# Layer 2's mask and maximum in one pass per head, and another order for the end of layer 3

### Which function is being tuned?

```python
def layer2(x, adjacency):                       # per graph, 8 heads
    scores = jnp.einsum('bhnd,bhmd->bhnm', q, k) / math.sqrt(D)
    scores = jnp.where(adjacency[:, None] == 0, -jnp.inf, scores)
    w = jax.nn.softmax(scores, axis=-1)
    out = jnp.einsum('bhnm,bhmd->bhnd', w, v)
    return out.transpose(0, 2, 1, 3).reshape(b, n, e) @ Wo.T + bo

def layer3(h, adj_mask):                        # per graph, 8 heads
    e = e1[:, :, :, None] + e2[:, :, None, :]
    e = jnp.where(adj_mask[:, None] == 0, -jnp.inf, e)
    e = jnp.where(e >= 0, e, 0.2 * e)
    attn = jax.nn.softmax(e, axis=-1)
    h_prime = jnp.einsum('bhij,bhjd->bhid', attn, Wh)
    return h_prime.transpose(0, 2, 1, 3).reshape(b, n, D_OUT)

x = _layernorm(x + layer2(x, adj))
x = _layernorm(x + layer3(x, adj))
```

### What was edited?

In layer 2 the one masked sum and the one reduction are replaced by eight instructions, one per head, which add the mask, write the sum and leave the row maximum; GpSimd subtracts the maximum instead of adding its negative. TensorE's next scores now wait for the maximum where they waited for the masked sum. In layer 3, from step 64 on, TensorE turns the next P before it multiplies the last one by the values, with two pairs of banks in turn (graphs 60 and 62 go to the first pair), and ScalarE takes the exponential before the small copy. From graph 57 on, the products with the values go to bank 6. Batch 14's residual sum goes from GpSimd to VectorE, two normalisations of batch 13 are put off to step 64, and batch 15 has a third set of statistics buffers.

```diff
+        def attend_bank(g):
+            return bank[7] if g < GRAPHS - 7 else bank[6]
+        def turned(g):
+            return pair[0] if g in (GRAPHS - 4, GRAPHS - 2) else pair[2]
...
# GpSimd, layer2: the maximum is subtracted (ALU.add -> ALU.subtract)
# GpSimd, layer3
                 if j == 0 and real(b - 2) and b - 2 < BATCHES - 1:
+                    if t == GRAPHS:
+                        norm_scale(3, b - 3, (b - 3) % 2, range(G))
+                        return
                     pool.wait_ge(sem("L3_on"), G * (b - 1))
...
                     norm_pow(pool, 3, b - 2, b % 2, b // 2)
-                    norm_scale(3, b - 2, b % 2, (0, 1))
+                    if t != GRAPHS - 1:
+                        norm_scale(3, b - 2, b % 2, (0, 1))
...
# ScalarE, layer3
-                    nc.scalar.copy(pT2[g % 2], pair[2]).then_inc(sem("L3_pT"), 1)
+                    nc.scalar.copy(pT2[g % 2], turned(g)).then_inc(sem("L3_pT"), 1)
+                if t >= GRAPHS:
+                    exp_of(t - 3)
...
+                if graph(g) and g != GRAPHS - 2:
+                    if g == GRAPHS - 1:
+                        heads_out(g - 1)
+                    heads_out(g)
+                if t < GRAPHS:
+                    exp_of(t - 3)
...
# VectorE, layer2
-                    need(dve, sem("L2_pT_mm"), t - 2)
-                    nc.vector.tensor_tensor(p, s, mask2[:, cols(t)].unsqueeze(1).unsqueeze(1).broadcast_to([128, 4, 2, N]), ALU.add)\
-                      .then_inc(sem("L2_masked"), 1)
...
-                    nc.vector.tensor_reduce(nmx2[t % 2][:], v3(P2[t % 3], HEADS), AX.X, ALU.max, negate=True)\
-                      .then_inc(sem("L2_max"), 1)
+                    need(dve, sem("L2_pT_mm"), t - 2)
+                    need(dve, sem("L2_less_max"), t - 1)
+                    for h in range(HEADS):
+                        last = nc.vector.tensor_tensor_reduce(P2[t % 3][:, cols(h)], bank[h // 2][:, cols(h % 2)], mask2[:, cols(t)],
+                                                              1.0, LOWEST, ALU.add, ALU.max, nmx2[t % 2][:, h:h + 1])
+                    last.then_inc(sem("L2_max"), 1)
...
# VectorE, layer3
+                if t == GRAPHS + 1:
+                    y = y_of(3, b - 2)
+                    dve.wait_ge(sem("L3_on"), G * (b - 1))
+                    nc.vector.tensor_tensor(y[:], y[:], x_of(b - 2), ALU.add).then_inc(sem("L3_y_done"), 1)
...
# TensorE, layer2
-                    need(pe, sem("L2_masked"), t)
+                    need(pe, sem("L2_max"), t)
...
# TensorE, layer3
+            def turn_over(g):
+                if not graph(g):
+                    return
+                pe.wait_ge(sem("L3_exp"), g + 1)
+                if g == GRAPHS - 4:
+                    pe.wait_ge(sem("L3_max"), GRAPHS - 1)
+                else:
+                    need_or(pe, sem("L3_pT"), g - 1 if g > GRAPHS - 4 else g, sem("L2_y_done"), BATCHES - 1)
+                for i in range(2):
+                    last = transposes(turned(g)[:, cols(i, W)], rows_of(g)[:, cols(i, W)], HQ)
+                last.then_inc(sem("L3_pT_mm"), 1)
...
+                if t >= GRAPHS:
+                    turn_over(t - 4)                # ahead of the products with the values
...
                     pe.wait_ge(sem("L3_pT"), g + 1)
-                    need(pe, sem("L3_on"), g)
+                    if g <= GRAPHS - 7:
+                        need(pe, sem("L3_on"), g)
+                    if g > GRAPHS - 7:
+                        pe.wait_ge(sem("L3_oT"), g)
...
                     pe.wait_ge(sem("L3_oT"), g + 1)
+                    if g >= GRAPHS - 7:
+                        pe.wait_ge(sem("L3_on"), g)
                     transposes(bank[7][:, 2 * N:4 * N], oT[g % 2], 2).then_inc(sem("L3_out_mm"), 1)
```

More of the change, by code:

```diff
@@ L178, in build @@
         yb = [sb(f"yb{s}", [128, W]) for s in range(4)]
-        bn = [sb(f"bn{s}", [128, G * 6]) for s in range(2)]
-        mv = [sb(f"mv{s}", [128, G * 3]) for s in range(2)]
-        ln = [sb(f"ln{s}", [128, 2 * G]) for s in range(2)]
+        bn = [sb(f"bn{s}", [128, G * 6]) for s in range(3)]
+        mv = [sb(f"mv{s}", [128, G * 3]) for s in range(3)]
+        ln = [sb(f"ln{s}", [128, 2 * G]) for s in range(3)]
         loopm = [sb(f"loopm{s}", [128, W]) for s in range(2)]
@@ L705, in layer2 @@
                     nc.gpsimd.tensor_tensor(v3(P2[t % 3], HEADS), v3(P2[t % 3], HEADS),
-                                            nmx2[t % 2][:].unsqueeze(2).broadcast_to([128, HEADS, N]), ALU.add)\
+                                            nmx2[t % 2][:].unsqueeze(2).broadcast_to([128, HEADS, N]), ALU.subtract)\
                       .then_inc(sem("L2_less_max"), 1)
@@ L723, in last_graphs @@
             def last_graphs(k, end):
-                b, s = BATCHES - 1, (BATCHES - 1) % 2
+                b, s = BATCHES - 1, 2
                 rstd = ln[s][:, G:2 * G]
@@ L966, in values_out, with heads_out, exp_of @@
                                v3(bank[6], G * HEADS)).then_inc(sem("L3_v"), 1)
+            def heads_out(g):
+                act.wait_ge(sem("L3_pv_mm"), g + 1)
+                need(act, sem("L3_out_mm"), g - 1)
+                nc.scalar.copy(oT[g % 2][:], attend_bank(g)[:, 0:2 * N]).then_inc(sem("L3_oT"), 1)
+            def exp_of(t):
+                if graph(t):
+                    act.wait_ge(sem("L3_less_max"), t + 1)
+                    p = rows_of(t)
+                    nc.scalar.activation(p, p, ACT.Exp).then_inc(sem("L3_exp"), 1)
             def layer3(t):
@@ L1010, in _ @@
         def _(dve):
-            for s in range(2):
+            for s in range(3):
                 nc.vector.memset(v3(mv[s][:], G)[:, :, 2:3], EPS)
@@ L1143, in layer2 @@
                 if graph(t):
-                    p = P2[t % 3].rearrange("p (s e n) -> p s e n", s=4, e=2)
-                    s = quad[:].rearrange("p (s e n) -> p s e n", s=4, e=4)[:, :, 0:2]
                     dve.wait_ge(sem("L2_s_mm"), t + 1)
                     need(dve, sem("L2_pT_mm"), t - 2)
-                    nc.vector.tensor_tensor(p, s, mask2[:, cols(t)].unsqueeze(1).unsqueeze(1).broadcast_to([128, 4, 2, N]), ALU.add)\
-                      .then_inc(sem("L2_masked"), 1)
+                    need(dve, sem("L2_less_max"), t - 1)
[3 more added lines that the diff above has]
+                    last.then_inc(sem("L2_max"), 1)
                 if t == GRAPHS - 2:
@@ L1153, in layer2 @@
                     stats_done(dve, 2, (b - 3) % 2)
-                if graph(t):
-                    dve.wait_ge(sem("L2_masked"), t + 1)
-                    need(dve, sem("L2_less_max"), t - 1)
-                    nc.vector.tensor_reduce(nmx2[t % 2][:], v3(P2[t % 3], HEADS), AX.X, ALU.max, negate=True)\
-                      .then_inc(sem("L2_max"), 1)
                 g = t - 4
@@ L1183, in last_graphs @@
             def last_graphs(k):
-                b, s = BATCHES - 1, (BATCHES - 1) % 2
+                b, s = BATCHES - 1, 2
                 y, m = y_of(3, b)[:, cols(k)], mv[s][:, 3 * k:3 * k + 3]
-                if k == 0:
-                    dve.wait_ge(sem("L3_norm_done"), BATCHES - 2)
                 dve.wait_ge(sem("L3_on"), GRAPHS - G + k + 1)
@@ L1357, in scores @@
                 if t < 2:
-                    pe.wait_ge(sem("L2_masked"), GRAPHS)
+                    pe.wait_ge(sem("L2_max"), GRAPHS)
                 need(pe, sem("L3_max"), t - 1)
@@ L1522, in layer3 @@
                     pe.wait_ge(sem("L3_pT"), g + 1)
-                    need(pe, sem("L3_on"), g)
+                    if g <= GRAPHS - 7:
+                        need(pe, sem("L3_on"), g)
+                    if g == GRAPHS - 7:
+                        pe.wait_ge(sem("L3_v"), BATCHES)
+                    if g > GRAPHS - 7:
+                        pe.wait_ge(sem("L3_oT"), g)
                     if g % G == 0:
@@ L1526, in layer3 @@
                     for h in range(HEADS):
-                        last = mm(bank[7][HP * (h % 4):HP * (h % 4) + HP, cols(h // 4)],
+                        last = mm(attend_bank(g)[HP * (h % 4):HP * (h % 4) + HP, cols(h // 4)],
                                   vx[g // G % 2][:, cols(HEADS * (g % G) + h, HP)], pT2[g % 2][:, cols(h)],
@@ L1530, in layer3 @@
                     last.then_inc(sem("L3_pv_mm"), 1)
[L1531 to L1536, removed]
+                if t < GRAPHS:
+                    turn_over(t - 4)
                 if graph(g):
                     pe.wait_ge(sem("L3_oT"), g + 1)
+                    if g >= GRAPHS - 7:
+                        pe.wait_ge(sem("L3_on"), g)
                     transposes(bank[7][:, 2 * N:4 * N], oT[g % 2], 2).then_inc(sem("L3_out_mm"), 1)
```

### What did one profiled run look like?

How to read it: one execution, slowest core, us unless ns; L and a number is a source line. 1 busy time by engine, 2 the same in 40 slices (tenths; PEclk the granted TensorE clock), 3 DMA queues, 4 the chain that set the end, 5 groups by cost and what they waited for, 6 DMA issues and landing times.

```text
span 674.3 us, 17570 instructions
## 1 busy us (share of the span) xinstructions
PE 624.2 (93%) x5965; PEld 458.1 (68%) x5994; DVE 567.4 (84%) x2452; ACT 523.3 (78%) x823; POOL 512.0 (76%) x542
## 2 busy tenths in 40 slices
PE   6999899999789999999999999889999999999984
PEld 4887677777456666666666667666676677676662
DVE  4999779998787888888888889778888888888884
ACT  3573688989678777777777776678998998998984
POOL 2677659999897787777767776568887778887786
PEclk9999999999899999999999999999999999999998
DMA  9910000000000040000000000000000001000011
GB/s 249 283 41 0 3 0 1 2 1 2 0 2 1 3 95 1 2 2 1 1 2 1 2 1 3 3 4 4 18 18 20 18 25 28 20 18 19 19 33 48
DMA packets 35925, 16.79 MB, mean 25 GB/s; under 512 B 8566, under 2 KB 35836, under 8 KB 35836
## 3 DMA queue, kind: packets, MB, share of 16 engines
q1 hardware_dynamic: 32368, 14.46, 8.4%
q10 hardware_dynamic: 3468, 1.20, 0.8%
HBM read 9.59 MB, written 4.19 MB: 20 GB/s over the span
## 4 chain that ended last, share of the span: by engine, by line
PE 64%; DVE 12%; ACT 10%; issue 7%; POOL 5%; ACTq 1%; DVEq 0%; POOLq 0%
PE pair L1243 20%; PE pair L1467 6%; PE pair L1527 5%; PE quad L1416 4%; ACT arena L973 4%; PE pair L1440 2%; PE pair L1434 2%; PE quad L1310 2%; PE pair L1403 2%; PE quad L1362 2%; PE pair L1387 2%; PE pair L1446 2%; PE quad L1319 2%; PE pair L1319 2%; PE quad L1296 2%
## 5 line engine op out<-in xcount | busy, mean ns | idle before, releaser
L705 POOL TENSOR_TENSOR arena<-arena,nmx 128x1024 f32<-128x1024 f32 x64 | 121.6, 1901 | 58.0 <-DVE nmx L1157 57.9
L1243 PE MATMUL pair<-identf,arena 128*128 128x128 f32 x880 | 121.8, 280 | 0.0
L571 POOL TENSOR_SCALAR X<-yb,ln 128x128 f32<-128x128 f32 x252 | 112.4, 458 | 5.1
L1243 PEld LDWEIGHTS pair<-identf,arena 128*128 128x128 f32 x880 | 94.3, 141 | 25.2 <-issue 25.0
L738 POOL TENSOR_TENSOR arena<-arena,nmx 128x1024 f32<-128x1024 f32 x38 | 72.1, 1897 | 31.4 <-DVE nmx L1131 31.4
L564 POOL TENSOR_TENSOR ln<-ln,neghalf 128x4 f32<-128x4 f32 x63 | 65.3, 1037 | 33.3 <-DVE ln L605 33.1
L920 ACT ACTIVATE arena<-quad 128x1024 f32<-128x1024 f32 x64 | 66.3, 1036 | 26.0 <-PE quad L1370 17.7
L1148 DVE TENSOR_TENSOR arena<-quad,mask 128x1024 f32<-128x1024 f32 x64 | 77.7, 1215 | 2.7 <-PE quad L1416 2.1
L1157 DVE TENSOR_REDUCE nmx<-arena 128x8 f32<-128x1024 f32 x64 | 78.0, 1220 | 1.7
L956 ACT ACTIVATE arena<-arena 128x1024 f32<-128x1024 f32 x64 | 68.1, 1064 | 2.1 <-POOL arena L705 2.1
L1131 DVE CUSTOM_DVE_ANT_0 arena<-quad,arena 128x128 f32<-128x128 f32 x304 | 66.9, 285 | 0.0
(11 more groups left out here) (214 smaller groups left out, 1496.3 us busy)
## 6 DMA issues: line engine op xcount, KB each, us to landing
X<-in_x SPq DMA_DIRECT2D x16, 256.0 KB, 5.5
arena<-in_adj SPq DMA_DIRECT2D x16, 256.0 KB, 5.7
out<-X SPq DMA_DIRECT2D x15, 256.0 KB, 2.4
mask<-sel SPq DMA_DIRECT2D x6, 256.0 KB
mask<-eT SPq DMA_DIRECT2D x48, 6.0 KB
out<-X SPq DMA_DIRECT2D x1, 192.0 KB, 2.1
nat_all<-in_L_gnn_W ACTq DMA_DIRECT2D x2, 64.0 KB, 5.2
w<-in_L_gnn_W ACTq DMA_DIRECT2D x2, 64.0 KB, 5.9
```

The costliest lines, as they stand in the source:

```text
L571: last = nc.gpsimd.tensor_scalar(x_of(b)[:, cols(g)], y_of(L, b)[:, cols(g)], ln[s][:, g:g + 1], ln[s][:, G + g:G + g + 1], ALU.add, ALU.mult)
L705: nc.gpsimd.tensor_tensor(v3(P2[t % 3], HEADS), v3(P2[t % 3], HEADS), nmx2[t % 2][:].unsqueeze(2).broadcast_to([128, HEADS, N]), ALU.add)\
L1243: last = nc.tensor.transpose(dst[:, cols(i)], src[:, cols(i)], identf[:])
```

### How fast was the old version?

| what | value |
|---|---|
| median of 3 runs | 676.14 us (675.87 to 676.25) |
| the profiled execution's own time | 676.01 us |
| its span | 674.3 us |
| TensorE (PE) busy | 624.2 us, 93% |
| VectorE (DVE) busy | 567.4 us, 84% |
| ScalarE (ACT) busy | 523.3 us, 78% |
| GpSimd (POOL) busy | 512.0 us, 76% |
| chain that ended last, by engine | PE 64%, DVE 12%, ACT 10%, issue 7%, POOL 5% |
| granted TensorE clock, mean | 0.995 |

### Did it help?

The edit hardly moved the run time (-0.38%).

The kernel takes 673.83 us after the change (median of 8 runs, 672.14 to 674.43), for 676.19 us before (8 runs, 675.87 to 676.53). The ratio is 0.9962, with a 95% interval of 0.9952 to 0.9973: 2.4 us or 0.38% faster. The profiled execution took 673.22 us, its span is 671.4 us.

The account below looks back on a forecast made before the run. The prediction took TensorE to set the pace in layer 2's steady state, with VectorE on the chain only at layer 2's end. Gains of 0.6 + 0.3 + 1.1 = 2.0 us gave 674.1 us, range 672.6 to 675.3 us.

Parts of the forecast that it names:

- No gain and no loss in layer 2's steady state: Layer 2's steady state: TensorE sets the pace; its new wait ends 1.1 us before it matters, so nothing changes.
- 0.6 us gained at the end of layer 2: End of layer 2: VectorE is on the chain with one mask and one reduction; fusing them gains 0.6 us.
- 0.3 us gained where layer 2's pipeline fills: Layer 2's start: filling the pipeline passes through the same mask and reduction work once; 0.3 us gained.
- 1.1 us gained in the drain: Layer 3's drain: two bank pairs save some 1.5 us over four graphs, a third taken back; 1.1 us left.
- The walk through the order: Layer 3's drain: ScalarE's own work and hand-overs to TensorE bound a graph at about 2.6 us.
- The strongest way to the slower side: Layer 2: pass doesn't overlap, takes 2.9 us, TensorE waits some 0.5 us per batch; near 682 us; slower-side chance 0.05.

Follow-up runs that it names:

- Layer 3's part alone: Whole change, but layer 2 keeps its separate mask and reduction as in the kernel before; 674.63 us, ratio 0.9979 to the kernel before.
- layer 2's part alone: Kernel before with only layer 2's fused mask-and-maximum pass, layer 3 left as it was; 675.47 us, ratio 0.9989 to the kernel before.

### Why was the prediction right in its sum and wrong in its terms?

The main cause of the measured outcome is the drain of layer 3. A second pair of banks for the turned P, together with the new order on TensorE and ScalarE, broke a closed loop. Before, ScalarE's big copy, the products with the values, the next turn and the next big copy followed one another, about 3.0 us a graph. After, the copies are 2.2 to 2.4 us apart and the last two 1.5 us, and the drain takes 15.45 us for 17.74 us. Layer 3's part alone took 674.63 us for 676.34 us before, with a drain of 15.46 us. With the new order but one pair of banks the kernel took 677.27 us and the drain 18.75 us; with two pairs but the old order it took 675.85 us and the drain 17.56 us. So it needs both. The remaining gain, 0.9 us by the median of a run with layer 2's fused pass alone, comes from where layer 2's pipeline fills. The loop of before, as its chain shows it (start us, us, what): big copy, products, turn, big copy:

```profile
663.78 1.01 ACT arena L973
...
664.83 0.64 PE pair L1527 x16
665.48 1.04 PE pair L1243 x8
...
666.54 1.02 ACT arena L973
```

The prediction was 674.1 us with a range of 672.6 to 675.3 us, and the measured 673.83 us lies inside. Its four steps fared as follows.

- **No gain and no loss in layer 2's steady state: right.** The fused pass was read off layer 3's rows as 1.76 us; it took 1.77 us. TensorE's next scores start 1.0 us after it, for an estimated 1.1 us. VectorE's busy time fell by 33.8 us, and the pace of the chain did not change: 202.7 us from the first group to the group at 406.53 (before, 204.56 to 407.31; after, 203.79 to 406.53).
- **0.6 us gained at the end of layer 2, since one mask and one reduction stand in the chain: wrong.** It lost 0.1 us: 6.55 us for 6.43 us between the same two points. The step took the two instructions off the path without asking what stood between them. VectorE's split of layer 3's first terms came right behind the mask, and the reduction after it. With the whole pass ahead of it (from 412.64 to about 414.4) the split begins 0.55 us later behind the reciprocal, and TensorE's transposes wait for it. Nor could the missing reduction give back its 1.22 us: TensorE's path to the copy that follows was close behind it (before, the last transposes ended at 417.59 and the copy began at 418.06). In all five kernels with the fused pass this stretch is 0.13 us longer than in the two without it.
- **0.3 us gained where layer 2's pipeline fills: the mechanism held, the size was too small.** The profile shows 0.73 us between layer 2's first scores and its steady state, and with layer 2's part alone the kernel took 675.47 us for 676.34 us. The chain of before has the mask and the reduction of the first two graphs whole there, though the prediction found VectorE on it only at the end of layer 2. VectorE began the work behind the first two at 174.01 us before and at 173.27 us after, 0.74 us sooner. The second graph's share does not show: the chain of after leaves VectorE there for TensorE's matmuls at a lower clock (the last section). The step took 0.58 us for one graph and then halved it. With an interval of 0.2 to 1.4 us this is the least sure of the sizes, and that the 0.74 us are what arrives at the steady state is read from one pair of traces, whose chains differ in between.
- **1.1 us gained in the drain, 1.5 us from closer copies less a third given back: the mechanism held, both sizes were off.** (A third off 1.5 us leaves 1.0 us.) The copies of graphs 59 to 63 gained 3.5 us (8.47 us for 11.98 us), and 1.2 us were given back, which leaves 2.3 us. The walk through the order expected 2.6 us a graph, held by ScalarE's whole work and hand-overs. The loop that formed is small copy, transposes, turn and products, 2.38 us, with the big copy beside it. ScalarE was close to the bound all the same: between its exponential and the small copy it stood only some 0.13 us a graph, so it was the hand-overs that the walk sized too large. The last copy comes after 1.50 us, because the small copy of graph 62 is put behind it; for that the last products wait (1.71 us behind the start of their copy, for 1.06 us before), which is half of what is given back. The other half is GpSimd, still at three normalisations when the last graph's statistics are ready: its last power starts 0.67 us after VectorE's last reduction, for 0.08 us before. VectorE's statistics give back nothing, 3.47 us from the last products to that reduction for 3.49 us. Counted to the last products, the closer loop gained 2.86 us where 1.5 us were forecast, and a fifth of it was given back where a third was.

So the sum held because errors met: 0.7 us too much at the end of layer 2, against 0.5 us too little at its start and 1.2 us too little in the drain; another 0.1 us was lost in layer 3 ahead of the drain. In the profiled execution that adds up to 2.8 us, for the forecast 2.0 us; the median of the timed runs gained 2.4 us, since the profiled execution is one of the quicker ones.

What the prediction did not see is what the chain of before says of the drain. It went through GpSimd from 653.80 to 660.76 and only then through TensorE (start us, us, what):

```profile
659.51 1.25 POOL yb L745
...
661.41 0.30 DVE yb L1207
...
661.85 0.65 PE pair L1527 x16
```

GpSimd's residual sum (L745) held VectorE's statistics, these held the output of graph 60, and that held the products of 661.85. Yet the copy that those products also needed had ended only at 661.60, so the whole detour over GpSimd was worth some 0.2 us there. A chain shows what ended last, not how close the next path is: with the sum put back on GpSimd in the changed kernel, 674.46 us, the loss was 0.6 to 0.8 us and not the whole gain. There the copies had become faster, and the chain runs over GpSimd and VectorE from 653.36 to the last store.

The strongest way to the slower side, a pass that does not overlap with scores in PSUM and the mask as its inputs, did not happen: its instructions start 0.21 us apart, as in layer 3. By its own rows that way would hardly have cost TensorE anything in the step they show, since 2.9 us from 319.84 end at about 322.7, where the next scores start; no row gave the 0.5 us of waiting in one step of each batch.

What stays open: why layer 3's part alone brought 1.7 us by the medians though its drain gained 2.3 us. Its profiled execution came 0.90 us late to layer 2's first scores, ahead of everything that this part changes. TensorE's first products of layer 0 are slower in it (the last section), and 0.55 us of the lateness stood already at a ScalarE copy at 17 us. One execution doesn't tell whether the timed runs were late for the same reason. Nor did any run take out alone the products' move to bank 6, the third set of statistics buffers, or the later place of graph 62's small copy.

### What carries over to other kernels?

In a drain, write down the loop of each graph across engines, in the order in which each engine has its instructions, and look for the buffer or the place in the order that closes it; a second buffer and an earlier place in the order may each be worth nothing alone (here 18.75 and 17.56 us, and 15.45 us together, for 17.74 us before). Before a fused instruction is booked as a gain, look at what ran between the two that it replaces, for that now runs behind both. And a fall in the busy time of an engine (here 34 us) is worth only what stands in the chain, here 0.9 us by the median.

### What did the runs show of the hardware that was not expected?

TensorE's granted clock falls for some microseconds where layer 1 goes over into layer 2 (from 206 to 666 us it is 1.00 before and after), and where it falls differs from kernel to kernel. The timeline of TensorE in the kernel before, and below it in the kernel with layer 2's part alone:

```profile
175.92 2.07 PE L1434 MATMUL pair<-vT_w,xT 128*128 128x128 f32 x8 [2.31 <-DVE z L1105]
177.92 1.24 PE L1416 MATMUL quad<-arena,hg 32*128 32x256 f32 x8
```

```profile
186.45 0.71 PE L1412 MATMUL quad<-arena,hg 32*128 32x256 f32 x8 [2.12 <-DVE nmx L1148]
...
187.93 1.97 PE L1239 MATMUL pair<-identf,arena 128*128 128x128 f32 x8
...
193.27 1.09 PE L1239 MATMUL pair<-identf,arena 128*128 128x128 f32 x8
```

After a wait of 2.31 us the same eight products take 2.07 us that take 1.16 us in the steady state, and the scores 1.24 us for 0.71 us. In the other kernel the clock stays full there and falls after a later wait of 2.12 us: eight transposes take 1.97 us, and 1.09 us a few microseconds on. These are 1.75 to 1.8 times as long, and the lower of the clock's two levels, 1.2 GHz for 2.4 GHz, fits them. The wait alone does not decide it: in the whole change TensorE waits only 1.22 us ahead of the same products, which take 1.96 us. The granted clock over 174 to 178 us is 0.74 before, 0.68 after and 1.00 with layer 2's part alone; over 186 to 190 us it is 1.00, 1.00 and 0.67.

The times of the runs go with it as follows. The 34 runs of the kernel before lie within 0.94 us, and those with a mean clock of 0.989 (five, 676.21 to 676.55 us) are no longer than those with 0.996 (five, 676.40 to 676.71 us). The kernels with the fused pass spread over 2.3 to 3.5 us, and their times go with the mean clock: the whole change took 672.14 us at 0.997 and 674.43 us at 0.992; with two pairs in the old order three runs at 0.998 took 674.03 to 674.48 us and two at 0.993 took 676.75 and 677.57 us. Layer 3's part alone, without the fused pass, spread over 1.6 us, nine of its ten runs within 0.6 us. The likely reading is that TensorE comes into the chain in that stretch once VectorE is quicker, so that a fall of the clock now counts. The chains agree: from 171.53 to 190.82 us that of the kernel before goes over VectorE and GpSimd, while that of the whole change goes through the slow matmuls (start us, us, what):

```profile
175.26 1.96 PE pair L1453 x8
177.22 1.17 PE quad L1435 x8
```

It was not tested by a run, and layer 3's part alone, which lacks the fused pass, has slow matmuls in its chain there too.

A second such difference lies at the start of layer 0, whose code is the same in every kernel. Timelines of the whole change and, below, of layer 3's part alone:

```profile
11.98 0.59 PE L1281 MATMUL quad<-bias,ones 128*128 128x512 bf16 x2
```

```profile
12.37 1.06 PE L1285 MATMUL quad<-bias,ones 128*128 128x512 bf16 x2
```

The eight products ahead of these take 3.19 us in the whole change and 3.62 us in the other, 3.37 us in the kernel before. Executions in which they take 3.62 us (layer 2's part alone, layer 3's part alone, two pairs in the old order) reach layer 2's first scores 0.5 to 0.9 us later than the kernel before, the others within 0.1 us of it. The durations fit a clock that rises later; the granted clock of the profile reads 1.00 throughout there and does not show it. The Trainium skill's page "TensorE: Matmul & The Clock Gate", Part 1, says of the rise out of the lower level that its point differs from run to run. These durations agree with it, but with one profiled execution of each kernel a difference between kernels could look the same.
